# A fused cross-attention and ternary feed-forward kernel: its opening reordered, its query scratch and its Wo load changed

## The diff under test

Wq, Wk and Wv are loaded ahead of the second weight. Their high parts are cast on ScalarE ahead of the first rounds, and their low parts are subtracted on VectorE between the rounds of the first and second weight; GpSimd no longer takes part. The last quarter of the sums of the first two weights is formed on VectorE. The third weight's sums are taken in the order 2, 3, 0, 1; its second half is loaded before its first, which takes the place of the first weight's first half and waits for half of that weight's rounds. Five x blocks are loaded early; four are given their statistics and two are normalised within the second weight's rounds; four instead of five are transposed before the first query product. The query scratch keeps the high part once (80 rows instead of 105), so two stores a group instead of three; each load of a half batch is made in two transfers, 32 rows and 80 rows. The first context loads are moved. Wo is loaded half-way through attention, at slot 16, into a place that is free then, and its high parts are copied in slot 30 instead of 31.

```diff
@@ buffers @@
-        raw_half = [scratch[:, n * HALF:(n + 1) * HALF] for n in range(3)]
-        raw_half.extend((probs_flat[:, 0:HALF], down_raw0[:], down_raw1[:]))
+        raw_half = [raw_twice[:], scratch[:, HALF:2 * HALF], scratch[:, 2 * HALF:3 * HALF], probs_flat[:, 0:HALF],
+                    raw_twice[:], down_last[:]]
+        x1_sb = ffn("x1_sb", [P, 4, D], F32)
+        wo_raw = x1_sb
...
+        ACT_SUMS = ((0, 1, 2), (0, 1, 2), (2, 3, 0, 1))
@@ SyncE @@
             load_weight(0, 1)
+            sp.dma_start(wq_raw[:], wq.rearrange("(c p) n -> p c n", p=P)).then_inc(s["wqkv_in"], 16)
+            sp.dma_start(wkv_raw[:, 0, :, :], wk.rearrange("(c p) n -> p c n", p=P)).then_inc(s["wqkv_in"], 16)
+            sp.dma_start(wkv_raw[:, 1, :, :], wv.rearrange("(c p) n -> p c n", p=P)).then_inc(s["wqkv_in"], 16)
             sp.wait_ge(s["init_ok"], 3)
             load_weight(1, 0)
             load_weight(1, 1)
-            sp.dma_start(wq_raw[:], wq.rearrange("(c p) n -> p c n", p=P)).then_inc(s["wqkv_in"], 16)
...
-            for i in range(3):
+            for i in range(5):
                 load_x(i)
+            load_weight(2, 1)
...
+            sp.wait_ge(s["tern_ok"], FB // 2)
             load_weight(2, 0)
-            load_weight(2, 1)
-            load_x(3)
-            load_x(4)
...
-                for a, part in enumerate((q_hi, q_hi, q_lo)):
+                for a, part in enumerate((q_hi, q_lo)):
...
-            sp.dma_start(q_d[:, AUG_AT:ROWS, :].rearrange("b a q -> b (a q)"),
-                         q_add_s.rearrange("a h q -> (a h q)").unsqueeze(0)
-                         .broadcast_to([B, (2 + AUG) * GROUPS * QCOL])).then_inc(s["q_add_in"], 16)
+            for at, many in ((Q_AUG, 2 + AUG), (Q_AUG + 2 + AUG, 2 + AUG), (Q_ROWS - 2, 2)):
+                sp.dma_start(q_d[:, at:at + many, :].rearrange("b a q -> b (a q)"),
+                             q_add_s[0:many].rearrange("a h q -> (a h q)").unsqueeze(0)
+                             .broadcast_to([B, many * GROUPS * QCOL])).then_inc(s["q_add_in"], 16)
...
-                sp.dma_start(q_st[0:ROWS, b % 2, 2 * h:2 * h + 2, :].rearrange("p g q -> p (g q)").bitcast(F32),
-                             q_d[b, :, 2 * h * QCOL:2 * (h + 1) * QCOL]).then_inc(s[f"qk_in{h}{b % 2}"], 16)
+                for at, many in ((0, DH), (DH, Q_ROWS)):
+                    sp.dma_start(q_st[at:at + many, b % 2, 2 * h:2 * h + 2, :].rearrange("p g q -> p (g q)").bitcast(F32),
+                                 q_d[b, 0:many, 2 * h * QCOL:2 * (h + 1) * QCOL]).then_inc(s[f"qk_in{h}{b % 2}"], 16)
...
+            load_ctx(2)
             store_keys(0)
             store_q(NG - 2)
...
-            load_ctx(2)
...
-                if b + 3 < B:
+                if 0 < b < B - 3:
                     load_ctx(b + 3)
...
+                if b == 0:
+                    load_ctx(3)
+                if b == B // 2:
+                    sp.wait_ge(s["xt_ready"], B)
+                    for g in range(GROUPS):
+                        rows = wo[g * HPG * DH:(g + 1) * HPG * DH, :].rearrange("(c d) n -> d c n", d=DH)
+                        sp.dma_start(wo_raw[DH * g:DH * (g + 1), :, :], rows).then_inc(s["f_wo_in"], 16)
-            sp.wait_ge(s["q_ready"], B)
             sp.wait_ge(s["v_ready"], B)
-            for g in range(GROUPS):
-                rows = wo[g * HPG * DH:(g + 1) * HPG * DH, :].rearrange("(c d) n -> d c n", d=DH)
-                sp.dma_start(wo_raw[DH * g:DH * (g + 1), :, :], rows).then_inc(s["f_wo_in"], 16)
@@ TensorE @@
-            for i in range(LEAD):
+            for i in range(LEAD - 1):
                 transpose_x(i)
...
                 project_q(j)
+                if j == 0:
+                    transpose_x(LEAD - 1)
@@ ScalarE @@
+            act.wait_ge(s["wqkv_in"], 48)
+            nc.scalar.copy(wk_hi[:].rearrange("p c (d g) -> p c g d", g=GROUPS),
+                           wkv_raw[:, 0, :, :].rearrange("p c (g d) -> p c g d", g=GROUPS)).then_inc(s["split_hi"], 1)
+            nc.scalar.copy(wv_hi[:], wkv_raw[:, 1, :, :]).then_inc(s["split_hi"], 1)
+            for c in range(DB):
+                nc.scalar.copy(wq_hi[:, c, :, :].rearrange("p h (d g) -> p h g d", g=GROUPS),
+                               wq_raw[:, c, :].rearrange("p (g h d) -> p h g d", g=GROUPS, h=HPG)
+                               ).then_inc(s["split_hi"], 1)
...
+                    if m == 1 and n == 2:
+                        act.wait_ge(s["aug_in"], 16 * AUG_DMAS)
+                        normal_x(0)
+                        normal_x(1)
...
-                if b == B - 1:
+                if b == B - 2:
                     split_wo()
@@ GpSimd @@
-            pool.wait_ge(s["wqkv_in"], 48)
-            nc.gpsimd.tensor_copy(wk_by_row[0], wk_raw).then_inc(s["split_hi"], 1)
-            nc.gpsimd.tensor_copy(wv_hi[:], wkv_raw[:, 1, :, :]).then_inc(s["split_hi"], 1)
...
@@ VectorE @@
+            def sum_last(m):
+                dve.wait_ge(s[f"w_in{2 * m + 1}"], 16)
+                nc.vector.tensor_reduce(part_sum[:, m, PIECES - 1:PIECES], raw_of(m, 1)[:, HALF // 2:HALF], AX_X, ALU.add,
+                                        apply_absolute_value=True).then_inc(s["dsum"], 1)
+
+            sum_last(0)
...
-                    if m == 1 and k in (3, 4, 5):
-                        normalise_x(k - 3)
+                    if m == 1 and k in (2, 3, 4, 5):
+                        normalise_x(k - 2)
+                if m == 0:
+                    sum_last(1)
+                    dve.wait_ge(s["split_hi"], SPLITS)
+                    nc.vector.tensor_tensor(wk_lo[:].rearrange("p c (d g) -> p c g d", g=GROUPS),
+                                            wkv_raw[:, 0, :, :].rearrange("p c (g d) -> p c g d", g=GROUPS),
+                                            wk_hi[:].rearrange("p c (d g) -> p c g d", g=GROUPS).bitcast(F32),
+                                            ALU.subtract).then_inc(s["split_lo"], 1)
+                    nc.vector.tensor_tensor(wv_lo[:], wkv_raw[:, 1, :, :], wv_hi[:].bitcast(F32), ALU.subtract
+                                            ).then_inc(s["split_lo"], 1)
...
```

More of the change, by code:

```diff
@@ L87, in xattn_ffn @@
     out_tok = out.rearrange("b s d -> (b s) d")
+    Q_ZERO = 2 * DH
+    Q_ROWS = 80
     k_d = nc.dram_tensor("k_scratch", [B, ROWS, GROUPS * KP], F32).ap()
-    q_d = nc.dram_tensor("q_scratch", [B, ROWS, GROUPS * QCOL], F32).ap()
+    q_d = nc.dram_tensor("q_scratch", [B, Q_ROWS, GROUPS * QCOL], F32).ap()
     q_add_s = nc.dram_tensor("q_add_scratch", [2 + AUG, H, S], F32).ap()
@@ L152, in raw @@
                 return early.enter_context(nc.sbuf_tensor(name, shape, dt))
-            down_raw1 = raw("down_raw1", [P, HALF], F32)
+            down_last = raw("down_last", [P, HALF], F32)
             q_add = raw("q_add", [P, H * (2 + AUG)], F32)
@@ L171, in xattn_ffn @@
         with ExitStack() as early:
-            down_raw0 = early.enter_context(nc.sbuf_tensor("down_raw0", [P, HALF], F32))
+            raw_twice = early.enter_context(nc.sbuf_tensor("raw_twice", [P, HALF], F32))
         ctx_hi = att("ctx_hi", [P, DB, KP], F32R)
@@ L219, in ffn @@
             return late.enter_context(nc.sbuf_tensor(name, shape, dt))
+        x1_sb = ffn("x1_sb", [P, 4, D], F32)
+        wo_raw = x1_sb
+        xm_sb = ffn("xm_sb", [P, D], F32)
+        wo_lo = ffn("wo_lo", [P, HPG, D], F32R)
         wo_hi = ffn("wo_hi", [P, HPG, D], F32R)
-        wo_lo = ffn("wo_lo", [P, HPG, D], F32R)
-        at_hi = ffn("at_hi", [P, 2, HPG, P], F32R)
-        at_lo = ffn("at_lo", [P, 2, HPG, P], F32R)
         xr_sb = ffn("xr_sb", [P, 2, D], F32)
-        xm_sb = ffn("xm_sb", [P, D], F32)
         x_round = ffn("x_round", [P, D], F32)
@@ L241, in xattn_ffn @@
         gap = ffn("gap", [P, P + 8], F32)
-        x1_sb = ffn("x1_sb", [P, 4, D], F32)
-        wo_raw = x1_sb
+        at_hi = ffn("at_hi", [P, 2, HPG, P], F32R)
+        at_lo = ffn("at_lo", [P, 2, HPG, P], F32R)
         silu_sb = ffn("silu_sb", [P, 2, 512], F32)
@@ L264, in xattn_ffn @@
         names = """const_in init_ok w_in0 w_in1 w_in2 w_in3 w_in4 w_in5 wqkv_in mask_put mask_t aug_ok any_ok aug_in
-            wsum wsum_all ctx_zero clip_ok tern_ok tern_t tern_put dve_self pool_init split_hi split_lo zero_out diag_ok rows_ready
+            wsum dsum wsum_all ctx_zero clip_ok tern_ok tern_t tern_put dve_self pool_init split_hi split_lo zero_out diag_ok rows_ready
             q_add_t q_add_t_ok q_add_out q_add_in
@@ L282, in xattn_ffn, with act_sums_before @@
         XR = 6
+        Q_AUG = Q_ZERO + HPG
         AUG_DMAS = AUG + 1
         SPLITS = DB + 2
+        ACT_SUMS = ((0, 1, 2), (0, 1, 2), (2, 3, 0, 1))
+        def act_sums_before(m):
+            return sum(len(pieces) for pieces in ACT_SUMS[:m])
         def exps_before(b, h, t):
@@ L332, in _ @@
             load_weight(1, 1)
-            sp.dma_start(wq_raw[:], wq.rearrange("(c p) n -> p c n", p=P)).then_inc(s["wqkv_in"], 16)
```

(65 more changed lines are left out.)

## The program it belongs to

```python
# x (32, 100, 512), ctx (32, 361, 512), 16 query heads in 4 groups, head size 32
Q, K, V = layernorm(x) @ Wq, ctx @ Wk, ctx @ Wv            # Wq 512x512, Wk and Wv 512x128
scores = Q @ K^T / sqrt(32) + slope[h] * (key - query)      # masked, then softmax over the keys
x = x + (softmax(scores) @ V) @ Wo
w = clip(round(w / mean|w|), -1, 1) * mean|w|               # for w_gate, w_up (2048x512), w_down (512x2048)
n = quant8(layernorm(x))                                    # per row, 8 bits
h = rms_norm(silu(n @ w_gate.T) * (n @ w_up.T)) * ln_weight
x = x + quant8(h) @ w_down.T
```

## The kernel as it stood

| | before |
|---|---|
| median of 3 runs | 1072.53 us (1072.28 to 1077.72) |
| time of the profiled execution | 1079.2 us |
| its span | 1077.1 us |
| PE busy | 991.0 us, 92% |
| DVE busy | 849.1 us, 79% |
| ACT busy | 735.2 us, 68% |
| POOL busy | 544.0 us, 51% |

### Profiler output for the unedited kernel

One profiled execution on the slowest core, in us unless ns is written; L12 is line 12 of the kernel. 1 busy time (PEld: TensorE's weight loads), 2 busy tenths in 40 slices (PEclk: granted clock), 3 DMA queues, 4 the chain that ended last, 5 costly groups with the idle time before them and its releaser, 6 DMA issues.

```text
span 1077.1 us, 17990 instructions
## 1 busy us (share of the span) xinstructions
PE 991.0 (92%) x6038; PEld 681.7 (63%) x6038; DVE 849.1 (79%) x1390; ACT 735.2 (68%) x1286; POOL 544.0 (51%) x648
## 2 busy tenths in 40 slices
PE   2669999799999999999999999779999999999997
PEld 1449989676777777677767776335555555555553
DVE  3667874478878888878887887759989999998886
ACT  3676753377777777777777676547777777777775
POOL 0623220145445544554454455557767677767663
PEclk9668999699999999999999999789999999999999
DMA  8925877755555555555555544210111100111100
GB/s 311 327 90 171 283 258 260 236 172 164 166 175 169 162 162 175 168 164 165 169 164 164 178 134 142 53 59 21 40 40 40 41 30 31 40 40 41 40 30 30
DMA packets 75865, 142.82 MB, mean 133 GB/s; under 512 B 7486, under 2 KB 34878, under 8 KB 75614
## 3 DMA queue, kind: packets, MB, share of 16 engines
q1 hardware_dynamic: 75774, 141.68, 41.8%
HBM read 95.12 MB, written 47.55 MB: 132 GB/s over the span
## 4 chain that ended last, share of the span: by engine, by line
PE 79%; DMA 6%; ACT 4%; DVE 4%; issue 4%; SPq 2%; POOL 1%; DVEq 0%; ACTq 0%; POOLq 0%
PE banks L732 16%; PE banks L545 10%; PE banks L584 8%; PE banks L784 7%; PE banks L621 7%; PE banks L608 7%; PE banks L715 6%; PE banks L538 5%; PE banks L512 3%; PE banks L633 2%; PE banks L775 2%; PE banks L472 2%; DMA x_sb<-in_x_dram 2%; PE banks L572 1%; ACT banks L844 1%
## 5 line engine op out<-in xcount | busy, mean ns | idle before, releaser
L1394 DVE TENSOR_REDUCE neg_max<-banks 100x2 f32<-100x724 f32 x256 | 234.0, 914 | 108.4 <-PE banks L584 105.5
L1159 POOL TENSOR_TENSOR psum<-probs 128x800 f32<-128x800 f32 x64 | 122.3, 1911 | 249.5 <-PE banks L633 229.7
L930 ACT ACTIVATE probs<-banks 128x800 f32<-128x800 f32 (+1 forms) x192 | 161.4, 841 | 76.3 <-PE banks L608 75.6
L1208 POOL TENSOR_TENSOR hw_sb<-h_sb,lnw_sb 128x512 f32<-128x512 f32 x100 | 141.5, 1437 | 39.9 <-DVE h_sb L1531 39.8
L584 PE MATMUL banks<-k_st,q_st 105*100 105x362 f32 x512 | 142.8, 360 | 5.4 <-DVE neg_max L1394 2.8
L1166 POOL TENSOR_TENSOR psum<-psum,probs 128x800 f32<-128x800 f32 x64 | 121.4, 1897 | 12.1 <-ACT probs L930 3.7
L584 PEld LDWEIGHTS banks<-k_st,q_st 105*100 105x100 f32 x512 | 73.7, 169 | 57.3 <-DVE neg_max L1394 31.5
L608 PE MATMUL banks<-q_st,k_st 105*128 105x400 f32 (+1 forms) x384 | 104.0, 352 | 5.4 <-ACT probs L930 5.4
L732 PE MATMUL banks<-gate_t,xq_t 128*128 128x512 bf16 x400 | 96.7, 385 | 3.9 <-DVE rden L1403 2.6
L732 PE MATMUL banks<-up_t,xq_t 128*128 128x512 bf16 x400 | 99.6, 383 | 0.0
L1403 DVE RECIPROCAL rden<-banks 128x100 f32<-128x100 f32 x128 | 97.9, 770 | 0.0
(11 more groups left out here) (164 smaller groups left out, 2186.8 us busy)
## 6 DMA issues: line engine op xcount, KB each, us to landing
q_st<-q_scratch SPq DMA_DIRECT2D x64, 328.1 KB, 3.3
k_st<-k_scratch SPq DMA_DIRECT2D x64, 297.0 KB, 3.7
ctx_sb<-in_ctx_dram SPq DMA_DIRECT2D x64, 256.0 KB, 2.9
q_scratch<-q_hi SPq DMA_DIRECT2D x16, 800.0 KB, 5.4
k_scratch<-k_hi SPq DMA_DIRECT2D x64, 181.0 KB, 2.8
ctx_sb<-in_ctx_dram SPq DMA_DIRECT2D x32, 210.0 KB, 3.4
q_scratch<-q_lo SPq DMA_DIRECT2D x8, 800.0 KB, 8.0
xr_sb<-in_x_dram SPq DMA_DIRECT2D x25, 256.0 KB, 2.8
```

Of the source, the lines that this page charges most:

```text
L930: nc.scalar.activation(probs[0:k, t, 2 * h * QCOL:2 * (h + 1) * QCOL].rearrange("p (g q) -> p g q", g=2), st_bank[0:k, :, 0:QCOL], ACT.Exp ...
L1159: nc.gpsimd.tensor_tensor(psum2[0:TILE_N[0], part], probs[0:TILE_N[0], 0, part], probs[0:TILE_N[0], 1, part], ALU.add).then_inc(s["psum_ha ...
L1208: nc.gpsimd.tensor_tensor(hw_sb[:, part], h_sb[:, i % 2, part], lnw_sb[:, part], ALU.mult).then_inc(s["f_hw"], 1)
L1394: nc.vector.tensor_reduce(neg_max[0:S, h, :, SHIFT_AT + r], sq_bank[0:S, :, 0:KP], AX_X, ALU.max, negate=True).then_inc(s["max_done"], 1)
```

## A guess before measuring

Three stretches were taken to bound the kernel where the change acts: opening, query products with the entry into attention, and last attention slot. Gains of 9 + 4 + 13 = 26 us turn 1072.5 into about 1047 us, range 1038 to 1057 us.

## Timing with the edit

Run time went down by 1.3%.

The changed kernel took 1061.4 us (median of 4 runs, 1060.21 to 1061.94) where the kernel before took 1075.12 us in the same comparison (1072.28 to 1078.24): a ratio of 0.987, with a 95% interval of 0.9833 to 0.9908. The gain is 13.7 us, about half of the 26 us forecast, and 1061.4 us lies above the range.

What follows compares the result with a forecast made beforehand.

Steps and rivals of the forecast that it cites:

- The Wo step: Last attention slot: Wo loaded half-way through attention and copied a slot earlier gives back about 13 us of 15.4 us.
- The opening: Up to the query products: second scale near 46 us, 7 us earlier, plus 2 us from x work: 9 us.
- Two terms: Opening: ScalarE's six casts mostly hide behind the mean; VectorE's six subtractions take about 0.6 us each.
- the 2 us of the earlier scale: Opening: moving one sum of four to VectorE starts the rounds 2 us earlier.
- The query products: From 110 us: with two query stores instead of three, PE sets the pace; 3 us gained over the remaining groups.
- The entry into attention: Between query products and attention: two query stores instead of three give about 1 us.
- The counter-case: Attention: two query loads per half delay queries 1 us in each of 32 slots, about 1079 us; slower given 0.03.

## Afterwards

### Why the prediction missed

**Main cause.** The kernel became 13.7 us faster (1075.1 to 1061.4 us, ratio 0.983 to 0.991) mainly because the second batch's keys reach TensorE (PE) sooner at the entry into attention, and because the rounds of the feed-forward weights end sooner, so that the query products start sooner. From the last query matmul to the end of slot 0, a stretch that was forecast to give 1 us, 38.0 to 38.9 us became 31.2 us; 6.6 us of it lies before PE takes the second batch's scores (22.1 us after the last query matmul before, 15.5 us now). The opening up to the first query matmul fell from 83.2 to 84.2 us to 79.0 us. Loading and copying Wo early, on which half of the forecast rested, gave nothing that its run tells from zero, and 1 to 2 us by an estimate from the traces. The kernel before is known from two traces, with spans of 1077.1 us (the first) and 1070.9 us (the second).

**The Wo step failed (13 us forecast).** The prediction read a 10.23 us transfer of Wo in the chain of waits, took the 15.4 us from 668.3 to 683.67 us for time that PE loses beside it, and counted nearly all of them as gain. PE was busy for 10.1 of these 15.4 us. With the late load and copy put back alone the kernel took 1060.9 us, against 1061.4 us with the early one, and the stretch from slot 30's last value transposition to the output projection took 19.77 and 19.72 us. The chain names what ended last; it doesn't tell how much earlier the next one ended. In slot 31, which has no projections of a next batch beside it, the chain runs through ScalarE's exponentials and PE's scores and brings VectorE to the work on Wo 7.3 us after the last value transposition of slot 30 begins, whatever the load does (663.42 after 656.08 us with the early load, 660.59 after 653.27 us with the late one). VectorE then needs 2.9 us for two subtractions before the maximum that PE waits for. Without these subtractions, the low part left out, the kernel took 1057.9 us and that stretch 16.28 us. In the traces of the kernel before, Wo's first copy began 8.8 and 7.8 us after that transposition, and the stretch took 21.6 and 20.6 us: an estimate from these is that the wait was exposed by 1 to 2 us, not 13. The run with the late load put back does not show those 1 to 2 us, since Wo's copy began there 6.3 us after the transposition. Whether the early load pays once VectorE's subtractions are moved out of slot 31 was not tried.

**The opening was right in mechanism and too large in size (9 us forecast, 4.2 to 5.2 us measured).** That GpSimd's subtractions stretch VectorE's rounds is confirmed: with them given back to GpSimd two roundings took 3.08 us instead of 0.86 us, and the last chunk of the first weight was stored by 48.7 us instead of 44.2 us. The Trainium skill, page "SBUF — State Buffer", section "Who interferes with whom", says that VectorE in its two-port modes, which an operation like this rounding can enter, contends with GpSimd for a shared pair of ports that one of them holds for its whole instruction. These rows agree, with a rounding (1.5 us) that lasts about as long as one of GpSimd's subtractions (1.3 to 1.75 us). The second scale was to come 7 us earlier and came 3.8 us earlier; the stretch from it to the query products was to get 2 us shorter and got 0.5 to 1.4 us shorter. Two terms were mis-sized. ScalarE's casts did not hide behind the mean: they start at 21.97 us, when Wv has landed, and keep ScalarE until the first ternary chunk, which begins to be stored at 27.15 us as against 27.20 us before, so that the 2 us of the earlier scale were lost. And the six subtractions on VectorE took 5.5 us in the chain, not 3.6 us: estimated from one with contiguous rows (0.57 us for 400 columns), the ones that reorder the columns took about 1.0 us each. Some 4 us of them delayed the second scale, whose sum PE had ready at 45.0 us. With the subtractions on GpSimd the kernel took 1062.8 us, so that this move by itself was worth about 1.4 us, which the intervals of the two measurements do not tell from zero. What the quarter of the sums moved to VectorE and the x blocks normalised early gave was not tried by itself.

**The query products: the wait was there, but most of the transfers' time was hidden (3 us forecast).** The prediction took x transfers that land 9 us after issue, behind three query stores, for time that PE loses. Both traces of the kernel before have these transfers in the chain of waits (9.39 us at 112.76 us in the first, 8.93 us at 110.89 us in the second), yet PE stood idle for them only once in the stage, for 1.8 us and 1.5 us. With two stores that wait is gone, but one of 1.2 us, for VectorE's rounding of the third weight, stands near the start of the stage. With the third store alone put back PE waited 1.2 us again and the stage took 98.6 us. It took 99.9 and 96.8 us in the kernel before and 96.9 us in the changed one: the gain of this step here lies between nothing and 3 us. Of the 3.1 us between the two traces before, 0.5 us is PE's idle time; the rest is that PE worked longer at its lower clock (granted clock 0.96 and 0.98 in the stage). In the first trace it was granted 0.50 from 160.9 to 164.3 us, after the 1.8 us without work; in the second it stayed at 1.00 after the wait of 1.5 us.

**The entry into attention was undersized (1 us forecast, 6.8 to 7.7 us measured).** The prediction saw the third query store there and not the six context transfers behind it. The chain of waits before and, below it, after, from SyncE's issue to PE's next scores:

```profile
187.76 1.38 SPq L317
...
190.45 1.28 SPq L317
...
193.63 1.43 SPq L388
...
196.01 7.06 DMA k_scratch<-k_hi
...
203.08 3.04 DMA k_st<-k_scratch
...
206.17 0.92 PE banks L584 x2
```

```profile
182.65 0.34 SPq L402
...
183.04 5.13 DMA k_scratch<-k_hi
188.19 3.15 DMA k_st<-k_scratch
...
191.38 0.61 PE banks L595 x2
```

Before, the key store that the chain runs through left SyncE 11 us after the last query part began to be split (184.99 us), behind a third query store and six context loads of up to 1.4 us each, and then landed in 7.06 us. After, it left 6.2 us after the split (176.81 us) and landed in 5.13 us. With the old order of the context loads alone put back the kernel took 1067.2 us and the entry 35.75 us; with the third store alone put back it took 1067.4 us and the entry 33.4 us. Both parts carry the gain. Their combination wasn't tried, so how they add up is open. The Trainium skill, page "DMA: Bandwidth & Descriptors", section "Two DMAs through the same engine are not ordered", says that within one queue of one DMA engine descriptors start in order but are pipelined. The rows are in line with it: the key store took 7.06 us to land where context loads stood ahead of it, 7.12 us with their old order alone put back, and 5.13 us where they had been moved behind it.

Part of this gain is PE's clock. In the entry PE was idle for 8.7 and 8.8 us before and 4.3 us after, and its busy time fell too, from 30.2 and 29.2 us to 26.9 us, with one and the same work. In the first trace before, PE had been busy for 0.7 us of the 4 us up to 196 us, and the granted clock was then 0.50, its lower level of 1.2 GHz, up to 212 us; over the entry it was 0.78 and 0.82 before and 0.95 after. With the late Wo load put back, an edit that lies elsewhere, the clock stayed at 1.00 in the entry, which then took 29.5 us. So of the 6.8 to 7.7 us about 4.4 us is waiting and 2.3 to 3.3 us is work at the higher clock.

**The counter-case did not occur.** That two query loads per half batch in place of one would make the queries 1 us late in each slot was the strongest way to a slower kernel; 30 slots took 448.98 us after and 448.76 to 448.94 us before.

### What to carry to other kernels

A wait in the chain is worth only its lead over the runner-up: before a load is moved, ask at what time the engine that uses it would have been free without it, and list what that engine does next. Read PE's own idle time beside the chain: a transfer of 9 or 10 us in it stood here beside 1.5 to 5 us without work on PE. A wait that is removed can also give back time in the work behind it, where the granted clock had fallen. Where one queue issues all transfers, read its timeline at each change of stage; bulk loads that nobody waits for yet belong behind the small stores and loads that the next stage waits for. Work taken off an engine that slows another must be paid somewhere: price it on its new engine with its own access pattern, and in full if the new engine is on the path.

### What was not expected of the hardware

- SyncE took 0.34 to 0.45 us to issue a transfer in quiet stretches and 1.1 to 1.4 us for each of the first three of a burst at the entry into attention (187.76 to 191.7 us in the kernel before), so that the issue itself was in the chain of waits.
- On VectorE a subtraction of 128x512 took 0.68 us with rows in order and 1.08 us with reordered columns; on ScalarE a cast took 0.64 and 1.12 us.
- Executions of the kernel before differed by 6 us (1072.3 to 1078.7 us). In two traces of it the 30 slots were alike within 0.2 us, and half of the 6.2 us between them lay in the query products, where PE was idle for 2.0 and 1.5 us but busy for 97.9 and 95.4 us, at a granted clock of 0.96 and 0.98.
- In the entry into attention the same work kept PE busy for 30.2 us at a granted clock of 0.78 and for 25.4 us at 1.00 (with the late Wo load put back).
